# First stage of an eight-layer kernel: keys and values by channel, biases in evictions, rims zeroed by Pool

## What was changed

Keys and values are formed by channel (weights of 64 x 128 held, 512 columns of data streamed), evicted into a new tile KVC with the bias and the keys' ReLU, and turned by 128 x 128 transpositions into the same KV; that is done for four images at a time. The units of T lose their bias products; the bias is added by the evictions, and Pool then multiplies T's four rim lines per third by 0 or 1. Pool no longer splits the biases nor copies YP into Y. The first weights lose the rows of biases (579 of 1,519 columns), the second the doubled weights of keys and values. The order of the work on TensorE, ScalarE and VectorE changes with it: the first convolution task comes before the keys and values are turned, and the numerators of scale 0 between the products and the transpositions of scale 1.

```diff
--- before.py
+++ after.py
@@ -46,9 +46,9 @@
...
-    [("center", P), ("mean32", 32), ("spread", 4 * P), ("ident", P), ("ones", P), ("rev", E), ("epsc", 1), ("epst", 1), ("epsa", 1), ("epsb", 1), ("brows", 3 * C + SCALES * 2 * C), ("pmask", 3)],
-    [("wq3", 3 * P), ("bq3", 3), ("wkv", 2 * P), ("dw5", 75), ("db5", 3), ("dwt", 6 * NBLK), ("db3", 3), ("id32", 32), ("dw3e", 3),
-     ("pwq", 6 * P), ("bqq", 3), ("pwkv", 12 * P), ("proj", 3 * P), ("bproj", 1), ("vkmask", P), ("headmask", 32), ("headspread", 4 * P)],
+    [("center", P), ("mean32", 32), ("spread", 4 * P), ("ident", P), ("ones", P), ("rev", E), ("epsc", 1), ("epst", 1), ("epsa", 1), ("epsb", 1)],
+    [("wq3", 3 * P), ("bq3", 3), ("wkv", P), ("bqt", 6), ("bkv", SCALES), ("rim", 4), ("dw5", 75), ("db5", 3), ("dwt", 6 * NBLK), ("db3", 3), ("id32", 32), ("dw3e", 3),
+     ("pwq", 6 * P), ("bqq", 3), ("pwkv", 6 * P), ("proj", 3 * P), ("bproj", 1), ("vkmask", P), ("headmask", 32), ("headspread", 4 * P)],
...
-
+            KVC = [[D5[2], D3[2]]] + [[sb(f"KVC{s}_{g}", [P, COLS], F32, sctx) for g in range(2)] for s in range(1, SCALES)]
+
...
-            YP_SET, T_SET, QKVP_SET, KV_SET, BIAS_SET, DIAG_SET, Y_SET = 1, 5, 8, 10, 13, 16, 18
+            YP_SET, T_SET, QKVP_SET, KV_SET, DIAG_SET = 1, 5, 8, 10, 13
...
+            VBANK, NBANK, MBANK = (0, 6, 6), (1, 7, 7), (6, 4, 4)
+            RIMS, KVC_ACT, KVC_DVE = 2, (2, 6, 8), (2, 2, 4)
             TROWS = [(1, 6), (7, 6), (13, 5)]
...
+                pool.memset(ones_of(0), 1.0).then_inc(prepared, 1)
 
                 pool.wait_ge(w_in[1], 16)
...
@@ -310,9 +288,16 @@
...
-                for h in range(2):
-                    pool.wait_ge(ln_done, h + 1)
-                    pool.tensor_copy(images(Y[:, h * HC:(h + 1) * HC]), images_of(YP, h)).then_inc(prepared, 1)
+                for j in range(3):
+                    pool.wait_ge(t_act, 6 * j + 6)
+                    pool.wait_ge(t_dve, 6 * j + 6)
+                    planes = slice(4 * j, 4 * j + 4)
+                    rows1, rows17 = T[:, planes, 1:2, NB:18 * NB], T[:, planes, 17:18, NB:18 * NB]
+                    cols1, cols17 = T[:, planes, 1:18, NB:2 * NB], T[:, planes, 1:18, 17 * NB:18 * NB]
+                    pool.tensor_scalar(rows1, rows1, wt("rim", 0, 1), None, ALU.mult)
+                    after_pool(pool, pool.tensor_scalar(rows17, rows17, wt("rim", 1, 1), None, ALU.mult))
+                    pool.tensor_scalar(cols1, cols1, wt("rim", 2, 1), None, ALU.mult).then_inc(rims_set, 1)
+                    pool.tensor_scalar(cols17, cols17, wt("rim", 3, 1), None, ALU.mult).then_inc(rims_set, 1)
...
@@ -336,7 +321,6 @@
                 for u, (j, hf, c) in enumerate(TUNITS):
                     r0, nr = TROWS[c]
                     if u == 0:
-                        pe.wait_ge(prepared, BIAS_SET)
                         pe.wait_ge(q_ready, 2)
                     elif u < 4:
                         pe.wait_ge(qkv_in, 2 * u)
@@ -347,55 +331,46 @@
                         for g in range(2):
                             half = slice(C * g, C * g + C)
                             y, x = r0 + q // 2, 1 + q % 2
-                            pe.matmul(bank(TBANK[u % 4][g])[32 * q:32 * q + 32, 0:nr * NB * 17],
-                                      wt("wq3", j * P + C * g + 32 * hf, 32, C * g, C * g + C),
-                                      YP[half, y:y + nr, NB * x:NB * (x + 17)],
-                                      start=True, stop=False, tile_position=(C * g, 32 * q))
-                    for q in range(4):
-                        for g in range(2):
-                            half = slice(C * g, C * g + C)
-                            y, x = r0 + q // 2, 1 + q % 2
                             mm = pe.matmul(bank(TBANK[u % 4][g])[32 * q:32 * q + 32, 0:nr * NB * 17],
...
                     mm.then_inc(t_ps, 1)
 
-                def kv_unit(s, u):
-
-                    pair_of = kv_pair(s, u)
-                    if (s, u) == (0, 0):
+                def keys_values(s, i):
+
+                    if s == 0:
                         pe.wait_ge(t_act, 18)
                         pe.wait_ge(t_dve, 18)
-                        pe.wait_ge(prepared, Y_SET)
                     elif s == 2:
                         pe.wait_ge(att_ready, 2)
-                    elif pair_of == (0, 1):
-                        pe.wait_ge(kv_ready, 2 if s == 0 else 4)
+                    taps = 1 if s == 0 else 3
+                    for j in range(taps):
+                        for g in range(2):
+                            a = C * g
+                            if s == 0:
+                                src, w = window(YP[a:a + C], 2 + 8 * i, 2, 8), wt("wkv", 0, P, a, a + C)
+                            else:
+                                src, w = (D3, D5)[s - 1][j][a:a + C, i * HC:(i + 1) * HC], wt("pwkv", ((s - 1) * 3 + j) * P, P, a, a + C)
+                            mm = pe.matmul(bank(2 * i + g), w, src, start=(j == 0), stop=(j == taps - 1), tile_position=(a, 0))
+                    mm.then_inc(kvc_ps, 1)
+
+                def by_pixels(s, u):
+
+                    pe.wait_ge(kvc_act, KVC_ACT[s])
+                    pe.wait_ge(kvc_dve, KVC_DVE[s])
                     for g in range(2):
...
+                        for h in range(2):
+                            for i in range(2):
+                                at = (u + 2 * h) * PIX + i * P
+                                mm = pe.transpose(bank(2 * u + g)[:, (2 * h + i) * P:(2 * h + i + 1) * P], KVC[s][g][:, at:at + P], wt("ident"))
                     mm.then_inc(kv_ps, 1)
 
                 def conv(t):
                     j, k = TASKS[t]
                     blocks = [i for i, b in enumerate(BLOCKS) if b[0] == k]
                     for n in range(2):
+                        pe.wait_ge(rims_set, RIMS * (j + 1))
                         if t >= 3:
                             pe.wait_ge(conv_in, 2 * (t - 3) + n + 1)
                         for i in blocks:
@@ -413,11 +388,12 @@
                     if s:
                         pe.wait_ge(ones_set, s)
                         pe.wait_ge(vk_ready, s)
+                        pe.wait_ge(num_out, 2)
...
@@ -433,13 +409,13 @@
                     mm.then_inc(den_ps, 1)
 
                 def numerators(s):
-                    if s < 2:
-                        pe.wait_ge(q_ready, 2 * s + 4)
-                    else:
+                    if s == 1:
+                        pe.wait_ge(q_ready, 6)
+                    if s == 2:
                         pe.wait_ge(num_out, 4)
...
@@ -458,7 +434,7 @@
 
                 def queries(s):
                     if s == 2:
-                        pe.wait_ge(num_out, 2)
...
@@ -468,30 +444,37 @@
                                                start=(j == 0), stop=(j == 2), tile_position=(a, C * h))
                     mm.then_inc(q_ps, 1)
 
+                for i in range(2):
+                    keys_values(0, i)
                 pe.wait_ge(prepared, DIAG_SET)
+                conv(0)
                 for u in range(2):
-                    kv_unit(0, u)
-                conv(0)
+                    by_pixels(0, u)
+                conv(1)
                 vk(0)
-                conv(1)
+                conv(2)
                 den(0)
-                for t in range(2, 6):
+                for t in range(3, 6):
                     conv(t)
 
                 pe.wait_ge(conv_in, 12)
                 pe.wait_ge(d3_ready, 3)
                 queries(1)
-                kv_unit(1, 0)
-                kv_unit(1, 1)
+                for i in range(2):
+                    keys_values(1, i)
                 numerators(0)
+                for u in range(2):
+                    by_pixels(1, u)
                 inverse(0)
                 vk(1)
                 pe.wait_ge(d5_ready, 3)
                 queries(2)
-                kv_unit(2, 0)
+                for i in range(2):
+                    keys_values(2, i)
                 den(1)
-                kv_unit(2, 1)
                 numerators(1)
+                for u in range(2):
+                    by_pixels(2, u)
                 inverse(1)
                 vk(2)
                 den(2)
@@ -509,6 +492,10 @@
                                            tile_position=(a, C * g))
                 mm.then_inc(proj_ps, 1)
 
+            def kvc_place(s, i, g):
+                return (KVC[s][g][:, :].rearrange("p (b x) -> p b x", b=NB)[:, :, i * P:(i + 1) * P],
+                        bank(2 * i + g).rearrange("p (x b) -> p b x", b=NB))
+
...
@@ -537,16 +524,20 @@
                 for u in range(len(TUNITS)):
                     act.wait_ge(t_ps, u + 1)
                     o, src = place(u, 0)
-                    act.activation(o, src, ACT.Copy).then_inc(t_act, 1)
-
-                def keys_values(s, u):
+                    act.activation(o, src, ACT.Identity, bias=wt("bqt", u // 3, 1)).then_inc(t_act, 1)
+
```

(97 more changed lines are left out.)

26 lines of the change are left out of this document (4 added, 22 removed).

## What the kernel has to compute

```python
def _conv(x, w, b, groups=1, pad=0):
    y = jax.lax.conv_general_dilated(x, w, window_strides=(1, 1), padding=[(pad, pad), (pad, pad)], ...)
    return y + b[None, :, None, None]

def _relu_linear_att(qkv):                          # HEADS = 8, DIM = 8
    B, C, H, W = qkv.shape
    qkv = qkv.reshape(B, -1, 3 * DIM, H * W)
    q = jax.nn.relu(qkv[:, :, :DIM])
    k = jax.nn.relu(qkv[:, :, DIM:2 * DIM])
    v = qkv[:, :, 2 * DIM:]
    v = jnp.concatenate([v, jnp.ones_like(v[:, :, :1])], axis=2)
    vk = jnp.einsum('bhdn,bhen->bhde', v, k)
    out = jnp.einsum('bhde,bhen->bhdn', vk, q)
    out = out[:, :, :-1] / (out[:, :, -1:] + EPS)
    return out.reshape(B, -1, H, W)
qkv = _conv(x, qkv_w, qkv_b)
s3 = _conv(_conv(qkv, dw3_w, dw3_b, groups=C3, pad=1), pw3_w, pw3_b, groups=HEADS)
s5 = _conv(_conv(qkv, dw5_w, dw5_b, groups=C3, pad=2), pw5_w, pw5_b, groups=HEADS)
att = _relu_linear_att(jnp.concatenate([qkv, s3, s5], axis=1))
return _conv(att, proj_w, proj_b)
```

## Where the time went without the edit

| | |
|---|---|
| time, median of 3 runs | 631.44 us (626.96 to 632.06) |
| the profiled execution: its time, its span | 627.8 us, 626.0 us |
| busy, share of the span | PE 83%, DVE 57%, ACT 45%, POOL 24% |
| first weights, wconst | 759.5 KB, 6.7 us from issue to landing; PE waits 9.1 us for them |
| second weights, wbuf of this stage | 2082.5 KB, 11.1 us from issue to landing |
| moved from 5 to 13 us, around the landing of these | mean 410 GB/s |
| ScalarE's evictions of 128x512 float32, one (lines 163, 527) | 0.60 and 0.69 us |

### One profiled run, no edit

One profiled execution on the slowest core, in us unless ns is written; L12 is line 12 of the kernel. 1 busy time (PEld: TensorE's weight loads), 2 busy tenths in 40 slices (PEclk: granted clock), 3 DMA queues, 4 the chain that ended last, 5 costly groups with the idle time before them and its releaser, 6 DMA issues. The chain is left out here.

```text
span 626.0 us, 12008 instructions
## 1 busy us (share of the span) xinstructions
PE 517.0 (83%) x5122; PEld 283.1 (45%) x5122; DVE 359.7 (57%) x574; ACT 284.4 (45%) x392; POOL 147.2 (24%) x140
## 2 busy tenths in 40 slices
PE   3889989977997975777888888757997898699994
PEld 1463347834224875776777542313333234333231
DVE  2344894255665458978867357474337696722534
ACT  2452222236551229999899336543671102333230
POOL 9900000010002002887977500015003002000000
PEclk9999999998999997999998887876999999799998
DMA  7000000020001006654552000110003000000000
GB/s 273 1 3 2 3 0 2 1 98 1 0 1 31 2 9 230 193 189 151 186 177 101 1 19 0 49 39 0 0 2 109 1 0 0 2 0 1 0 18 17
DMA packets 7989, 29.90 MB, mean 48 GB/s; under 512 B 864, under 2 KB 2176, under 8 KB 7552
## 3 DMA queue, kind: packets, MB, share of 16 engines
q1 hardware_dynamic: 7936, 29.14, 13.8%
HBM read 28.47 MB, written 0.67 MB: 47 GB/s over the span
## 5 line engine op out<-in xcount | busy, mean ns | idle before, releaser
L1009 PE MATMUL PS<-GX,OH 128*128 128x64 f16 x2304 | 76.1, 197 | 26.8 <-DVE OH L1171 17.7
L1009 PEld LDWEIGHTS PS<-GX,OH 128*128 128x128 f16 x2304 | 73.2, 101 | 31.7 <-issue 18.9
L1096 ACT ACTIVATE DIST<-BC,wbuf 128x2048 f16<-128x2048 f16 x24 | 48.0, 2001 | 2.2 <-DMA BC<-idx_dram 0.5
L1898 DVE TENSOR_SCALAR HID<-PS,wbuf 128x512 f32<-128x512 f32 x32 | 23.8, 750 | 41.6 <-PE PS L1791 41.6
L1171 DVE TENSOR_SCALAR OH<-BC,wbuf 128x2048 f16<-128x2048 f16 x48 | 45.2, 965 | 2.6 <-DMA BC<-idx_dram 2.6
L1099 ACT ACTIVATE OH<-DIST 128x2048 f16<-128x2048 f16 x24 | 45.9, 1911 | 0.9 <-PE PS L1009 0.2
L944 POOL TENSOR_TENSOR V<-SQ 128x512 f32<-128x512 f32 x18 | 28.2, 1569 | 58.8 <-DVE SQ L1182 58.1
L144 PE MATMUL PS<-X,wconst 128*128 128x512 f32 x32 | 20.3, 768 | 23.4 <-DMA wconst<-pack_dram 9.1
L1837 ACT ACTIVATE HID<-PS,wbuf 128x512 f32<-128x512 f32 x32 | 22.0, 687 | 36.2 <-PE PS L1791 36.2
L163 ACT ACTIVATE SQ<-PS 128x512 f32<-128x512 f32 x16 | 9.6, 597 | 63.5 <-PE PS L144 63.5
L1787 PE MATMUL PS<-Y,wbuf 64*128 64x512 f32 x128 | 36.5, 615 | 2.2 <-DVE HID L1898 1.5
(11 more groups left out here) (301 smaller groups left out, 954.6 us busy)
## 6 DMA issues: line engine op xcount, KB each, us to landing
BC<-idx_dram SPq DMA_DIRECT2D x36, 512.0 KB, 4.5
wbuf<-pack_dram SPq DMA_DIRECT2D x1, 2082.5 KB, 11.1
wbuf<-pack_dram SPq DMA_DIRECT2D x1, 1656.0 KB, 7.3
wbuf<-pack_dram SPq DMA_DIRECT2D x1, 1494.5 KB, 6.3
wbuf<-pack_dram SPq DMA_DIRECT2D x1, 820.0 KB, 12.6
wconst<-pack_dram SPq DMA_DIRECT2D x1, 759.5 KB, 6.7
wbuf<-pack_dram SPq DMA_DIRECT2D x1, 732.0 KB, 4.0
wbuf<-pack_dram SPq DMA_DIRECT2D x1, 602.5 KB, 3.8
```

What stands on the lines that cost most here:

```text
L1009: mm = pe.matmul(o, OH[:, s % NOH, qh, t * P:(t + 1) * P], src, start=(qh == 0 and part == 0), stop=(qh == 1 and part == 1))
L1096: after_act(act, act.activation(DIST[:, :], BC[:, s % NBC, :], ACT.Abs, bias=wt("negq1")))
L1898: dve.tensor_scalar(HID[:, n % 8, :], bank(2 + n % 4), wt("b1_3", 2 * e + m, 1), 0.0, ALU.add, ALU.max).then_inc(hid_in_v, 1)
```

## Expected

TensorE was taken to bound nearly all of the changed first 130 us. 2.9 + 0.7 - 0.7 = 2.9 us, allowed as 3.5, plus 0.4 and 1.0 at scales 1 and 2, gave 5 us: 626.5 us, range 622 to 631.

## On the chip

New time over old: 0.9898, so faster.

| | before | after |
|---|---|---|
| median of the timed executions | 629.20 us (626.27 to 632.06) | 622.14 us (619.21 to 623.33) |
| ratio over all these executions, with its 95% interval | | 0.9898 [0.9855, 0.994] |
| the profiled execution: its time, its span | 627.8, 626.0 us | 623.3, 621.5 us |
| busy, share of the span | PE 83%, DVE 57%, ACT 45%, POOL 24% | PE 82%, DVE 59%, ACT 48%, POOL 23% |
| second stage begins (its first product) | 134.28 us | 130.43 us |

So the change is worth 1.0%, 0.6 to 1.5% by the interval.

The account below looks back on a forecast made before the run.

Parts of the forecast that it names:

- The units of T: TensorE, first stage: dropping the bias products, 0.18 us a unit, over eighteen units gives back about 2.9 us.
- The price of a transposition: TensorE, keys and values of each scale: 16 transpositions at 0.24 us, 3.9 us.
- Scale 0: Keys and values there: 4.9 us become about 1.7 of products plus 3.9 of transpositions, 0.7 us more.
- Scale 1: Keys and values there: 11.3 us become 9.1; transpositions wait for evictions, so 0.4 of 2.2 us is kept.
- Scale 2: Keys and values there: 11.3 us become 9.1; transpositions wait for evictions, so 1.0 of 2.2 us is kept.
- The load: Start of the kernel: first weights shrink by 0.29 MB, saving some 0.7 us.
- The rival: ScalarE's split, strided evictions take twice 0.6 us on the path at all scales: about 634 us; no separate chance given.

Follow-up runs that it names:

- the shared evictions: Changed kernel with exchanged convolution tasks, plus VectorE evicting one of scale 1's two groups of keys and values, ScalarE the other: 616.26 us, ratio 0.9801 to the kernel before.

## Looking back

### Why the prediction was right

The forecast was 5 us less, 0.8%; measured were 1.0% less (0.9898, interval 0.9855 to 0.994), by the medians 7.1 us. The main cause is the one that led the forecast: TensorE no longer adds the bias of T (the shifted copies that its convolutions read) by products of its own. With that part alone in the kernel before, the median fell from 628.77 to 625.1 us (ratio over all executions 0.9927, interval 0.9895 to 0.9958), by the ratios about 0.7 of the 1.0%; the intervals are wide.

That the total came out so near is in part luck. The median of 622.14 us lies at the lower end of the range of 622 to 631, and the gain at the border of the 1% that the forecast thought likelier not to be passed. The terms miss by more than the sum: transpositions were priced 1.9 us too high at each of the three scales, and in no term stand a wait of 1.60 us before the denominators and stretches at half rate, which made the profiled execution 3.67 us longer than that of before ahead of T, and 1.6 us longer in the queries of scale 1.

- **The units of T: right.** Forecast 2.9 us; in the traces the units went from 15.68 to 12.71 us, 2.97 less. The working given (18 x 0.18) makes 3.2: 0.18 us is the price in a unit of 408 columns, and every third unit, of 340, has 0.14 (29.07 to 29.21 us in the kernel before). The evictions with a bias took 0.54 to 0.64 us instead of 0.45 to 0.58, still less than the 0.71 us that TensorE needs for a unit; Pool's rim operations took 0.97 us each, and no product waited for a rim.
- **The price of a transposition: off by two.** The forecast took 3.9 us for 16 transpositions, 0.24 us each. They take 1.97 us, 0.12 us each. The row that it rested on, of transpositions in a later stage, counts 32 records in 3.9 us, and I took two records for one transposition, as for other float32 products; it is one. The code there (four transpositions a step, eight steps) would have told it. A single transposition lasts 0.27 us from start to end (a median of 273 ns), but the next starts 0.12 us after it. The Trainium skill, "TensorE: Matmul & The Clock Gate", Part 4: PE-mode transpose, gives about 275 ns for a 128 x 128 transposition of bfloat16 in a kernel's context; by that figure 16 of them one after the other would be 4.4 us, an estimate. The trace agrees with the page for a single one, here in float32, and not with the estimate: the row of 16 took 1.97 us, and the measurement decides.
- **Scale 0: nearly right, for the wrong reason.** Forecast was 0.7 us more. Keys, values and transpositions took 1.92 + 1.9 = 3.8 us instead of 4.89 (of which 0.86 us were a unit at half rate, 1.91 us where other traces have 1.05). But TensorE then came to the denominators before VectorE had masked what they need, and stood for 1.60 us, so the scale cost 3.8 + 1.6 = 5.4 us, 0.5 more than before and 1.4 more than before at the full rate. With VectorE's mask moved ahead of its edge work the wait fell to 0.41 us. Doing each transposition twice left the stretch from the first convolution task to the queries of scale 1 at 43.74 us, as it was, since the second set ran in that wait. So the sum of scale 0 was held by VectorE's order of work, which the forecast had not looked at.
- **Scale 1: met by chance.** Forecast 0.4 us less, measured 0.04 less (16.38 to 16.34 us), with the queries at half rate (4.54 us). In three traces of kernels that are alike there and ran these queries at the full rate (2.93 us) the stretch took 14.73 us, 1.65 less than before. The products of keys and values, which the forecast put at 5.2 us without a row for it, took 5.42.
- **Scale 2: mis-sized.** Forecast 1.0 us less, measured 3.12 (17.08 to 13.96 us); the cheaper transpositions are the greater part of the difference, since here they are on the path: with every transposition done twice the stretch was 1.6 us longer (queries at 105.13, inverse at 120.72, 15.6 us).
- **The load: right in sign, not in size.** Forecast 0.7 us. The first product started at 9.3 us in the mean of four traces with the long first load and at 7.8 in that of six with the short one, 1.5 us. Timed alone, with the bias rows moved from the first weights to the second in the kernel before, it is 0.9976 with an interval of 0.9945 to 1.0007, so a gain in time is not shown.
- **The rival, evictions twice as long on the path, 2.5 us lost a scale: half right.** A half of 64 partitions took 0.68 us on ScalarE and 0.75 on VectorE, near the 0.60 to 0.69 us of whole ones, so two in place of one did take twice as long. They stand on the path, too: at scale 1 TensorE waits 1.11 us for eight of them in a row and then 1.37 us, before the inverse, for the evictions of the turned blocks; at scale 2 it waits 1.33 us before the inverse, which starts 0.1 us after ScalarE's last such eviction (the profile names no cause there). The kernel before has no wait at these places. No loss came of it in the traces, because TensorE needs 7.4 us for products and transpositions of a scale where its products took 11.3.

Keys and values alone, with T as before, measured 0.9978 (interval 0.9949 to 1.0008), so it is not shown that this half of the change gains anything by itself in this order of work. Part of its gain went into waits that the faster TensorE met: exchanging two convolution tasks, so that VectorE's second long chain starts earlier, and letting the queries of scale 1 wait for the 3x3 results alone took the changed kernel from 0.9898 to 0.9806, and the trace lost the wait of 1.60 us, one of 1.97 us before the queries, and their half rate. The same exchange in the kernel before measured 1.0002 (interval 0.9982 to 1.0023).

Not settled: whether the change makes the half rate in these queries likelier. It stood in five of seven traces with the new keys and values and the old order of tasks, and in none of three with the old keys and values, always after a wait of about 1.97 us, which the others have as well. In all five the projection ahead of T had run at half rate for a part, too (7.05 to 7.58 us for its twelve records), and in the two others it had not (5.39 and 5.42); with the old keys and values one trace had 7.07 us there and full-rate queries. Nor is it settled why the exchange's 2.1 us in the trace of the kernel before are not in its time.

### What to carry to other kernels

Work that went over to an engine's spare time saved here what it had cost on the engine that bounds the stage: a bias in an eviction that had to be done anyway made the eviction up to 0.09 us longer, hidden under TensorE's products, while a bias by products was about 0.17 us a unit on the path. After such a saving look at the next wait, and re-order: here one exchange of two tasks gave about as much again as the whole change (0.9898 to 0.9806). Before a row becomes a price, find out from the code how many instructions its records are, and divide the busy time by their number: the mean of one is longer where they overlap.

### What the runs showed of the hardware

- TensorE's products ran at two rates, about a factor of two apart, in the same code: the first four records of the stage in 1.95 us or in 3.75, sixteen records of the normalisation in 2.05 and 3.79; twelve of the projection, at the lower rate for a part of them, in 5.39 and 7.52. The stretch up to the first unit of T varied by 3.9 us between traces of kernels that are alike there. With products on zeroed data in the waits the rate was full from 8.3 us on in both traces that have them. The times still spread, from 613.73 to 619.90 us; with the exchange and the shared evictions added, four executions lay within 609.67 to 611.73 us. The Trainium skill, "TensorE: Matmul & The Clock Gate", Part 1: The HAM clock gate, says that the point at which the clock rises varies, since what decides it does not start anew with the kernel. The traces agree that it varies: without fillers the full rate was there by 15.4 us in the kernel before and at about 22 us in the changed one. Why it does, no run here shows.
- The granted clock of the profile does not always show it. In these stretches (us, busy us of PE, PEld, DVE, ACT and POOL with counts, granted clock, DMA share, GB/s) the changed kernel has 1.00 where its products take twice as long, up to about 22 us, and 0.62 at the slow queries; the kernel with doubled transpositions has 0.50 in the same early stretch (first the changed kernel, then that with doubled transpositions):

```profile
16.00:20.00 4.00, 2.69 (x9) 1.83 (x8) 1.82 (x2) 0.00 (x0) 0.00 (x0) 1.00 0.00 0
...
87.00:90.00 3.00, 3.00 (x20) 1.25 (x24) 2.93 (x3) 0.00 (x0) 0.00 (x0) 0.62 0.00 0
```

```profile
16.00:20.00 4.00, 2.69 (x5) 1.17 (x4) 1.06 (x1) 0.28 (x1) 0.00 (x0) 0.50 0.00 0
```

- The rest of the kernel, the same code in all, took 487 to 494 us in the traces (span less the start of the second stage). A gain of one or two us in one stage can be read from a trace and yet not from a few timed executions.
